# Preparation of the token loop: projections ahead of the next group's convolution, first loads of step sizes behind dt's stores

## The chip, the cores and the metric

The kernel runs on one core of a Trainium2 chip. The metric is the time of one execution in device microseconds (us). The engines have the names of the profile: PE (matmuls), DVE (VectorE), ACT (ScalarE), POOL (GpSimd) and SP (it issues the DMAs, in the order of its program). Each engine works through its own program in order and meets the others at semaphores.

## What is computed

Four layers, each an attention or scan block and a mixture of experts, over 8 sequences of 256 tokens of 128 features. The change lies in the fourth layer's first block, a selective scan:

```python
xz = x @ W_in
x_ssm, z = jnp.split(xz, 2, axis=-1)
xc = jnp.transpose(x_ssm, (0, 2, 1))
kern = conv_w[:, None, :]
xc = jax.lax.conv_general_dilated(xc, kern, (1,), [(d_conv - 1, 0)], feature_group_count=d_inner)
xc = xc + conv_b[None, :, None]
x_conv = jax.nn.silu(jnp.transpose(xc, (0, 2, 1)))
ssm = x_conv @ W_x
Bm = ssm[..., :d_state]
Cm = ssm[..., d_state:2 * d_state]
dt = jax.nn.softplus(ssm[..., -1:] + dt_bias)
A = -jnp.exp(A_log)
def step(h, inp):
    xt, Bt, Ct, dtt, det = inp
    A_bar = jnp.exp(A[None] * dtt[:, :, None])
    h = A_bar * h + dtt[:, :, None] * Bt[:, None, :] * xt[:, :, None]
    yt = jnp.einsum('bdn,bn->bd', h, Ct)
    return (h, yt)
```

The input of the block is normalized per token (mean and variance over the 128 features). Afterwards y + D * x_conv is multiplied by silu(z), projected by W_out, normalized and added to the stream.

## The kernel before

All eight blocks (a0, f0, a1, f1, a2, f2, a3, f3) lie in one program. The 2048 tokens are four groups of 512 (GROUPS), each of two sequences (PAIR) and four tiles of 128 tokens (TILES). SBUF is one arena, in which PLACE gives each buffer its byte per partition; buffers of different blocks share places.

Block a3 has two parts. The **preparation** (scan_tensor up to its first fill, scan_scalar, scan_pool, scan_vector, scan_queue) goes over the four groups. For each group:

- DVE makes the head: moments, then normalized rows (L252), with the power of the variance from POOL between them (L261). PE turns the rows into bank 7 (head_tensor, L267), ACT copies them into a padded buffer (padded_head, L1084).
- PE does the convolution as four shifted matmuls for each half of the 256 channels (conv, L1096), W_in being folded into the taps, and z (L1104). ACT takes each of the four results through Silu (silus, L1239 and L1244).
- PE projects (projections): B and the value v under dt (L1116), x_conv turned to tokens (L1124), C (L1129, in bank 7 as the head). ACT copies C (c_raw, L1254).
- DVE and ACT make softplus: v_col (L1370), left = v + bias (L1380), mag (L1385), ACT's Exp (L1257) and Ln (L1259), and on DVE dt (L1412) and u = x_conv * dt (L1414).
- dt and u are each cut into three bf16 parts, a rounding and a remainder in turn. For dt ACT rounds (L1266) and DVE takes the remainder (L1421); for u POOL does both (cast L1321, subtract L1324).
- SP stores z, x_conv * D, B, the three parts of dt (L1537) and the three of u (L1541) to DRAM. Buffers are doubled; semaphores st0 and st1 count the stores of even and odd groups.

PE's order before is conv(0), and then for each group: head and convolution of g+1, projections of g. In projections a wait (L1126) holds C until the padded head of g+1 has left bank 7. On ACT the order of a turn is padded head and Silus of g+1, then C, Exp, Ln and dt's roundings of g. On DVE the head of g+1 stands ahead of the softplus of g. On POOL the head of g+1 stands ahead of u's roundings of g.

Behind the preparation, SP waits for all stores (L1544), then loads the step sizes of the first 16 tokens (bring_dt, 12 DMAs, L1551), then the operands of the drive (bring_drive, L1560 and L1564). With the step sizes PE fills two PSUM banks at a time with arguments (fill_two, L1147), ACT takes their Exp into the decay buffer (decays, L1281): 32 fills are the first chunk. ACT waits for all stores ahead of the first, because the decay buffers lie over the preparation's buffers.

The **token loop** then goes over the 256 tokens on DVE: state times decay (L1448), plus the drive B * u, which PE puts into PSUM (drive, L1163; L1455); PE reads out with C (L1177). Beside it the next chunk's decays are made.

Of the kernel before, what the change touches and what calls it, by code (L numbers as in the profile page):

```python
# [15 lines left out]
SEQ = 256  # L16
# [3 lines left out]
TILES = GT // P  # L20
# [35 lines left out]
    "a3_alog": 172032, "a3_winx": 172544, "ap_parts": 173568,  # L56
    "pos_b": 176640, "a1_bias3": 178176, "a1_last3": 178960, "a1_one3": 179232, "ones_row": 179488,
    "a3_wc": 180288, "a3_wz": 184384, "a3_wx": 185408, "a3_skip": 186464, "a3_dtb": 187488,
    "tmp": 0, "b_left": 32768,
    "xpad": 69632, "xc_t": 73984, "u_parts": 82176, "dt_parts": 94464, "b_parts": 106752, "zs": 112896, "xd": 121088,  # L60
    "decay": 0, "a_stat": 131072, "dt_mov": 147456, "u_mov": 155648, "b_stat": 163840,
    "c_stat": 167936, "c_raw": 176192, "h": 180288, "gated": 188480, "gated_t": 189504, "xd_in": 190528, "zs_in": 191552,
    "a3_wout": 192576,
# [40 lines left out]
def build(nc, t, out):  # L104

    ctx = ExitStack()
    with ctx:
# [777 lines left out]
        def moe_vector(dve, k, g, last):  # L885
# [102 lines left out]
            if k == "f0":  # L988
# [7 lines left out]


        SS_SEMS = ("pads", "in_psum", "in_act", "proj_psum", "c_raw", "v", "chain", "sp_vec", "sp_act", "b_round", "b_left",
                   "dt_round", "dt_left", "u_steps", "st0", "st1", "a_moved", "x_moved", "c_zero",
                   "dt_in0", "dt_in1", "dt_in2", "dt_in3", "u_in0", "u_in1", "rows_in", "arg", "decay", "ah", "h", "b", "y", "cs",  # L1000
                   "t_chain", "gated", "gt_psum", "gt", "proj", "t_var", "t_rstd", "t_norm", "t_add")
        ss = {s: sem(f"a3_{s}") for s in SS_SEMS}
# [20 lines left out]
        XS_MOVED = 16 * GROUPS  # L1023
        XS_BACK = XS_MOVED + 16 * NSEQ
        CHAIN = 3
        STORES = 2 + PAIR + 2 * PARTS

        ap_scr = nc.dram_tensor("ap_scr", [PARTS, 2, DI, P], BF16).ap()
        bp_scr = nc.dram_tensor("bp_scr", [2, PAIR, PARTS, SEQ, 2, P], BF16).ap()
# [57 lines left out]
        def scan_tensor(pe):  # L1087
# [20 lines left out]
            def projections(g):  # L1108
                q = g % 2
                pe.wait_ge(ss["in_act"], in_psum(g, "x1"))  # L1110
                if g:
                    pe.wait_ge(ss["v"], g)
                    pe.wait_ge(ss["b_left"], 2 * (g - 1) + 1)
                for i in range(TILES):
                    for h in range(HALVES):
                        m = pe.matmul(bank[:, 6, i * 65:(i + 1) * 65], xc_t[:, q, h, i * P:(i + 1) * P], w["a3_wx"][:, h, 0:65],  # L1116
                                      start=h == 0, stop=h == 1)
                m.then_inc(ss["proj_psum"], 1)
                if g:
                    pe.wait_ge(ss["sp_vec"], softplus(g - 1, "u"))  # L1120
                for i in range(TILES):
                    for h in range(HALVES):
                        lo = (i % 2) * DI + h * P
                        m = pe.transpose(bank[:, 4 + i // 2, lo:lo + P], xc_t[:, q, h, i * P:(i + 1) * P], ident[:, :])  # L1124
                m.then_inc(ss["proj_psum"], 1)
                pe.wait_ge(normed_t_ready, unit_no("a3", min(g + 1, GROUPS - 1)) + 1)  # L1126
                for b in range(PAIR):
                    for h in range(HALVES):
                        m = pe.matmul(bank[b * N_STATE:(b + 1) * N_STATE, 7, 0:SEQ], w["a3_wx"][:, h, 65:65 + N_STATE],  # L1129
                                      xc_t[:, q, h, b * SEQ:(b + 1) * SEQ], start=h == 0, stop=h == 1)  # L1130
                m.then_inc(ss["proj_psum"], 1)
# [62 lines left out]
            pe.wait_ge(ss["pads"], 4)  # L1194
            conv(0)
            for g in range(GROUPS):
                if g + 1 < GROUPS:
                    if g:
                        pe.wait_ge(ss["c_raw"], g)
                    head_tensor(pe, unit_no("a3", g + 1), 7)  # L1200
                    conv(g + 1)
                projections(g)

            pe.wait_ge(ss["in_act"], in_psum(GROUPS - 1, "x1"))
            for f in range(0, FILLS, 2):
# [25 lines left out]
        def scan_scalar(act):  # L1231
# [15 lines left out]
            silus(0)  # L1247
            for g in range(GROUPS):
                q = g % 2
                if g + 1 < GROUPS:  # L1250
                    padded_head(act, g + 1)
                    silus(g + 1)
                act.wait_ge(ss["proj_psum"], projected(g, "c"))
                act.activation(c_raw[:, g, :], bank[:, 7, 0:SEQ], ACT.Copy).then_inc(ss["c_raw"], 1)  # L1254
                left, mag, one, log = (tmps[:, q, n, :] for n in range(4))
                act.wait_ge(ss["sp_vec"], softplus(g, "mag"))
                act.activation(mag, mag, ACT.Exp, scale=-1.0).then_inc(ss["sp_act"], 1)  # L1257
                act.wait_ge(ss["sp_vec"], softplus(g, "w1"))
                act.activation(log, one, ACT.Ln).then_inc(ss["sp_act"], 1)  # L1259
                for part in range(PARTS):  # L1260
                    act.wait_ge(ss["sp_vec"], softplus(g, "dt"))
                    if part:
                        act.wait_ge(ss["dt_left"], 2 * g + part)
                    elif g >= 2:
                        act.wait_ge(ss[f"st{q}"], 16 * STORES * (g // 2))
                    act.activation(dt_parts[:, q, part * TILES:(part + 1) * TILES, :], left.rearrange("p (i d) -> p i d", d=DI), ACT.Copy)\  # L1266
                       .then_inc(ss["dt_round"], 1)

            def decays(f):
                c, k = divmod(f, FILLS)  # L1270
                act.wait_ge(ss["arg"], f + 1)
                if k == 0:
                    if c >= 2:
                        act.wait_ge(ss["h"], 2 * CH * (c - 1))
                    else:
                        for q in range(2):
                            act.wait_ge(ss[f"st{q}"], 16 * STORES * 2)
                dg, kb = fill_place(f)
                k8 = dg * (FILLS // QD) + kb
                to = decay[c % 2].rearrange("p a t d u -> p (a t) (d u)")[:, :, 16 * k8:16 * (k8 + 1)].rearrange("p x (d u) -> p x d u", u=2)  # L1280
                act.activation(to, bank[:, f % 2, :].rearrange("p (d x u) -> p x d u", d=8, u=2), ACT.Exp).then_inc(ss["decay"], 1)  # L1281
# [20 lines left out]
        def scan_pool(pool):  # L1302
# [6 lines left out]
            for g in range(GROUPS):  # L1309
                q = g % 2  # L1310
                if g + 1 < GROUPS:
                    head_pool(pool, unit_no("a3", g + 1))
                left = tmps[:, q, 1, :].rearrange("p (i d) -> p i d", d=DI)
                pool.wait_ge(ss["sp_vec"], softplus(g, "u"))
                if g >= 2:
                    pool.wait_ge(ss[f"st{q}"], 16 * STORES * (g // 2))
                for part in range(PARTS):
                    to = u_parts[:, q, part * TILES:(part + 1) * TILES, :]
                    if part:
                        pool.wait_ge(ss["u_steps"], u_step(g, f"left{part - 1}"))  # L1320
                    pool.tensor_copy(to, left).then_inc(ss["u_steps"], 1)  # L1321
                    if part < PARTS - 1:
                        pool.wait_ge(ss["u_steps"], u_step(g, f"round{part}"))
                        pool.tensor_tensor(left, left, to, ALU.subtract).then_inc(ss["u_steps"], 1)  # L1324
# [181 lines left out]
        def scan_queue(sp, load):  # L1506
# [7 lines left out]
            for dg in range(QD):  # L1514
                for i in range(PARTS):
                    lo = QUAD * dg + 6 * i
                    sp.dma_start(a_stat[lo:lo + 6, :, :], ap_scr[i, :, dg * 64:(dg + 1) * 64, :].rearrange("b d n -> b (d n)")[None, :, :]
                                 .to_broadcast([PARTS, 2, 64 * P])).then_inc(ss["a_moved"], 16)

            sp.wait_ge(steps["f2"], GROUPS * STEPS["f2"])  # L1520
            rows = xs_scr.rearrange("(g t p) d -> g p t d", t=TILES, p=P)
            for g in range(GROUPS):
                sp.dma_start(rows[g], stream[:, g * TILES:(g + 1) * TILES, :]).then_inc(ss["x_moved"], 16)
            for g in range(GROUPS):
                q, (pg, pp), done = g % 2, divmod(g, 2), ss[f"st{g % 2}"]
                tiles_of = lambda scr: scr[g * GT:(g + 1) * GT, :].rearrange("(t p) d -> p t d", p=P)
                sp.wait_ge(ss["in_act"], in_psum(g, "z1"))
                sp.dma_start(tiles_of(zs_scr), zs[:, q, :, :]).then_inc(done, 16)
# [6 lines left out]
                for part in range(PARTS):  # L1535
                    sp.wait_ge(ss["dt_round"], PARTS * g + part + 1)
                    sp.dma_start(dtp_scr[part, :, :, g, :].rearrange("b (i p) d -> p (b i) d", p=P),  # L1537
                                 dt_parts[:, q, part * TILES:(part + 1) * TILES, :]).then_inc(done, 16)
                for part in range(PARTS):
                    sp.wait_ge(ss["u_steps"], u_step(g, f"round{part}"))  # L1540
                    sp.dma_start(up_scr[pg, part, :, :, pp, :].rearrange("b (i p) d -> p (b i) d", p=P),  # L1541
                                 u_parts[:, q, part * TILES:(part + 1) * TILES, :]).then_inc(done, 16)
            for q in range(2):
                sp.wait_ge(ss[f"st{q}"], 16 * STORES * 2)  # L1544

            def bring_dt(c, dg):
                if c:
                    sp.wait_ge(ss["arg"], FILLS * (c - 1) + 16 * (dg // 2 + 1))
                for i in range(PARTS):
                    lo = QUAD * dg + 6 * i  # L1550
                    sp.dma_start(dt_mov[lo:lo + 6, :, :], dtp_scr[:, :, c * CH:(c + 1) * CH, :, dg * 64:(dg + 1) * 64].rearrange("j b t a d -> (j b) (t a) d"))\  # L1551
                      .then_inc(ss[f"dt_in{dg}"], 16)

            def bring_drive(sc):
                if sc >= 2:
# [16 lines left out]
                for to, scr in ((xd_in, xd_scr), (zs_in, zs_scr)):  # L1572
                    sp.dma_start(to, scr.rearrange("(s c t) d -> c s t d", s=NSEQ, c=NCH)[c]).then_inc(ss["rows_in"], 16)

            for dg in range(QD):
                bring_dt(0, dg)
            for sc in range(2):
                bring_drive(sc)
            sp.wait_ge(ss["x_moved"], XS_MOVED)
# [387 lines left out]
```

## Time and profile before

| | us |
|---|---|
| median of 3 runs | 2449.52 |
| lowest and highest run | 2442.83, 2450.09 |
| the profiled execution | 2450.01 |
| its span, first to last instruction | 2448.1 |
| preparation of a3, in the span | 1316 to 1455 |
| first step of the token loop on DVE | 1495.86 |
| granted TensorE clock, mean of the span | 0.758 of 2.4 GHz |

Over the whole span PE is busy for 2009.7 us, DVE for 1449.5, ACT for 892.3 and POOL for 213.9. Each row of the trace in order of time has a start and a duration, the engine, the line, the operation and the tiles, the number of instructions merged, and in brackets the idle time ahead of it with what ended it. Times are counted from the start of the span.

### The profile page before, as it was taken

What the parts mean: (1) busy time and instruction counts of PE and PEld (TensorE: products, weight loads), DVE (VectorE), ACT (ScalarE), POOL (GpSimd) and SP (SyncE); (2) the same over time, 40 slices, a digit from 0 to 9 for tenths busy, and PEclk for the clock granted to TensorE, in tenths of its full rate; (3) what the DMA queues carried; (4) which work ended last, traced back from release to release, by engine and by line L of the source; (5) the groups of instructions that cost most, each with busy time, mean ns of one, the idle gap of its engine ahead of it and who ended that gap; (6) DMA issues with size and microseconds to landing.
All of it is one profiled execution on the core that took longest, in us unless ns stands there. A gap on an engine that the chain in (4) does not pass through costs nothing.

```text
span 2448.1 us, 41915 instructions
## 1 busy us (share of the span) xinstructions
PE 2009.7 (82%) x15732; PEld 1266.7 (52%) x15732; DVE 1449.5 (59%) x3752; ACT 892.3 (36%) x1505; POOL 213.9 (9%) x215
## 2 busy tenths in 40 slices
PE   2699976687875677899997438999999999979996
PEld 1477753455553444567775224444444444437775
DVE  5843335655565455422334555999999999953332
ACT  1444423333432333443432234444444434313331
POOL 0400000000000000000001330001010101000000
PEclk9899987777887677899999665555555555569998
DMA  6000022212002122100001333111211111110000
GB/s 244 0 1 0 0 48 47 57 37 40 2 0 54 41 57 57 47 1 0 0 0 35 90 104 51 44 44 39 46 41 43 40 45 42 35 75 1 0 0 17
DMA packets 173102, 93.31 MB, mean 38 GB/s; under 512 B 90032, under 2 KB 166752, under 8 KB 172128
## 3 DMA queue, kind: packets, MB, share of 16 engines
q1 hardware_dynamic: 171432, 91.08, 15.1%
q8 instruction: 90, 1.47, 0.3%
q10 hardware_dynamic: 1536, 0.40, 0.1%
q14 instruction: 44, 0.36, 0.0%
HBM read 68.09 MB, written 22.96 MB: 37 GB/s over the span
## 4 chain that ended last, share of the span: by engine, by line
PE 43%; issue 33%; DVE 15%; ACT 3%; POOL 2%; DMA 2%; SPq 1%; ACTq 0%; POOLq 0%; DVEq 0%
PE bank L815 10%; PE bank L798 9%; PE bank L1177 5%; PE bank L1147 5%; DVE arena L1455 4%; DVE arena L1448 4%; PE bank L1163 3%; DMA arena<-arena 2%; PE bank L1096 2%; ACT arena L1281 1%; PE bank L466 1%; DVE arena L490 1%; PE bank L522 1%; PE bank L567 1%; POOL rstd L261 1%
## 5 line engine op out<-in xcount | busy, mean ns | idle before, releaser
L815 PEld LDWEIGHTS bank<-arena 128*128 128x128 f32 x3520 | 422.1, 198 | 58.0 <-issue 40.7
L815 PE MATMUL bank<-arena 128*128 128x128 f32 x3520 | 427.7, 282 | 16.4 <-DVE y L983 14.6
L1281 ACT ACTIVATE arena<-bank 128x512 f32<-128x512 f32 x512 | 277.9, 595 | 390.1 <-PE bank L1147 390.1
L798 PE MATMUL bank<-normed_t,arena 128*128 128x512 f32 x896 | 408.7, 605 | 7.3 <-DVE arena L926 4.4
L1448 DVE TENSOR_TENSOR arena<-arena 128x512 f32<-128x512 f32 x512 | 330.9, 692 | 80.6 <-ACT arena L1281 46.0
L980 DVE SCALAR_TENSOR_TENSOR y<-bank,gates,y 128x128 f32<-128x128 f32 x480 | 135.2, 344 | 354.0 <-PE bank L815 352.3
L1147 PEld LDWEIGHTS bank<-arena 18*128 18x128 bf16 x4096 | 201.7, 115 | 254.9 <-ACT arena L1281 184.1
L1455 DVE TENSOR_TENSOR arena<-bank,arena 128x512 f32<-128x512 f32 x512 | 330.2, 691 | 0.0
L1147 PE MATMUL bank<-arena 18*128 18x64 bf16 x4096 | 275.9, 281 | 58.8 <-DMA arena<-dtp_scr 32.9
L1177 PE MATMUL bank<-arena 128*32 128x256 f32 x2048 | 276.8, 634 | 2.1 <-DVE arena L1455 2.1
L798 PEld LDWEIGHTS bank<-normed_t,arena 128*128 128x128 f32 x896 | 166.9, 194 | 188.4 <-issue 175.2
L872 ACT ACTIVATE arena<-bank,f_b 128x512 f32<-128x512 f32 x256 | 174.3, 687 | 246.2 <-PE bank L798 245.3
L490 DVE TENSOR_REDUCE arena<-bank 128x2 f32<-128x512 f32 (+1 forms) x256 | 148.2, 620 | 145.9 <-PE bank L469 87.5
L1163 PE MATMUL bank<-arena 18*128 18x256 bf16 x1024 | 217.6, 401 | 18.9 <-DVE arena L1455 17.3
L624 ACT ACTIVATE arena<-bank 128x512 f32<-128x512 f32 (+1 forms) x256 | 131.4, 545 | 148.7 <-PE bank L534 80.8
L874 ACT ACTIVATE arena<-bank 128x512 f32<-128x512 f32 x176 | 103.4, 598 | 174.8 <-PE bank L798 174.7
L466 PE MATMUL bank<-arena 96*128 96x256 bf16 (+1 forms) x512 | 106.7, 308 | 73.5 <-DVE arena L490 35.5
L522 PE MATMUL bank<-arena 99*128 99x256 bf16 x256 | 86.9, 339 | 78.2 <-DMA arena<-arena 78.2
L1163 PEld LDWEIGHTS bank<-arena 18*128 18x128 bf16 x1024 | 86.1, 108 | 51.1 <-DVE arena L1455 38.9
L267 PE MATMUL bank<-ident,normed 128*128 128x128 f32 x132 | 27.4, 327 | 97.8 <-DVE normed L252 97.8
L1177 PEld LDWEIGHTS bank<-arena 128*32 128x32 f32 x2048 | 51.4, 140 | 107.5 <-issue 92.2
L466 PEld LDWEIGHTS bank<-arena 96*128 96x128 bf16 x512 | 41.4, 108 | 126.1 <-DVE arena L490 79.5
(266 smaller groups left out, 2000.7 us busy)
## 6 DMA issues: line engine op xcount, KB each, us to landing
arena<-q_scr SPq DMA_DIRECT2D x48, 192.0 KB
arena<-k_scr SPq DMA_DIRECT2D x48, 192.0 KB
arena<-dtp_scr SPq DMA_DIRECT2D x192, 48.0 KB
arena<-up_scr SPq DMA_DIRECT2D x128, 72.0 KB
arena<-bp_scr SPq DMA_DIRECT2D x128, 36.0 KB
arena<-in_f_up SPq DMA_DIRECT2D x2, 2048.0 KB
arena<-in_f_down SPq DMA_DIRECT2D x2, 2048.0 KB
q_scr<-arena SPq DMA_DIRECT2D x8, 384.0 KB, 2.6
```

The costliest lines, as they stand in the source:

```text
L466: i = pe.matmul(to[:, j, 0:keys], q_stack[rows, h0 + j, b, qt * P:(qt + 1) * P], k_stack[rows, h0 + j, b, 0:keys], start=not (k == "a2" an ...
L490: dve.tensor_reduce(mh_max[:, 2 * b + qt, 0, h0:h0 + 2], scores, AX_X, ALU.max, negate=True)\
L798: pe.matmul(bank[:, u % 4, :], up[:, u * P:(u + 1) * P], normed_t[:, :], start=True, stop=True)\
L815: m = pe.matmul(bank[:, 4 + i % 2, t_ * D:(t_ + 1) * D], hidden(k, i, f, slice(t_ * P, (t_ + 1) * P)), down[:, (h0 + f) * D:(h0 + f + 1) * ...
L872: m = act.activation(hidden(k, i, f), bank[:, u % 4, :], func, bias=w[f"{k}_b1"][:, u:u + 1])
L980: m = dve.scalar_tensor_tensor(y[:, t_, :], part, gates[:, t_, gate:gate + 1], y[:, t_, :], ALU.mult, ALU.add)
L1147: m = pe.matmul(bank[:, n, dd * 64:(dd + 1) * 64], a_stat[rows, kb * 8 + dd, :], dt_mov[rows, :, kb * 8 + dd].rearrange("r (t a) -> r a t" ...
L1163: m = pe.matmul(bank[:, 2 + pg + 2 * (s_ % 2), pp * DI:(pp + 1) * DI], b_stat[rows, sc % 2, 2 * tq + pp, :], u_mov[rows, sc % 2, 2 * tq + ...
L1177: m = pe.matmul(bank[QUAD * pair:QUAD * (pair + 1), 6 + c % 2, 0:DI], c_flat[:, lo:lo + QUAD], hstate[:, s_ % 2, pair, :], start=tt == 0, ...
L1281: act.activation(to, bank[:, f % 2, :].rearrange("p (d x u) -> p x d u", d=8, u=2), ACT.Exp).then_inc(ss["decay"], 1)
L1448: dve.tensor_tensor(hstate[:, s_ % 2, of, :], hstate[:, (s_ + 1) % 2, of, :], decay[c % 2][:, of, tt // 2, :, tt % 2], ALU.mult)\
L1455: dve.tensor_tensor(now, bank[:, 2 + n + 2 * (s_ % 2), :].rearrange("p (a d) -> p a d", d=DI), now, ALU.add)\
```

## The change

projections(g) moves ahead of the head and convolution of g+1 on PE, which now wait for C's copy of g (c_raw); the wait in projections goes. On ACT, C's copy comes first, then the padded head of g+1, Exp and Ln of g, the Silus of g+1, and dt's roundings of g. The stores of u get semaphores of their own (st_u0, st_u1). In the last group SP waits for all other stores, issues the loads of step sizes, and only then stores u. The first chunk's decays wait for st0 and st1, the second chunk's for st_u0 and st_u1; for that the buffers have other places in the arena: those stored under st lie under the first decay buffer, tmp, u_parts and xpad under the second.

```diff
-    "tmp": 0, "b_left": 32768,
-    "xpad": 69632, "xc_t": 73984, "u_parts": 82176, "dt_parts": 94464, "b_parts": 106752, "zs": 112896, "xd": 121088,
+    "xc_t": 0, "zs": 8192, "xd": 16384, "b_parts": 24576, "dt_parts": 30720, "b_left": 55296,
+    "tmp": 65536, "u_parts": 98304, "xpad": 122880,
...
-        STORES = 2 + PAIR + 2 * PARTS
+        STORES = 2 + PAIR + PARTS
...
                 m.then_inc(ss["proj_psum"], 1)
-                pe.wait_ge(normed_t_ready, unit_no("a3", min(g + 1, GROUPS - 1)) + 1)
...
             for g in range(GROUPS):
+                projections(g)
                 if g + 1 < GROUPS:
-                    if g:
-                        pe.wait_ge(ss["c_raw"], g)
+                    pe.wait_ge(ss["c_raw"], g + 1)
                     head_tensor(pe, unit_no("a3", g + 1), 7)
                     conv(g + 1)
-                projections(g)
...
+                act.wait_ge(ss["proj_psum"], projected(g, "c"))
+                if g == 0:
+                    act.wait_ge(ss["a_moved"], AP_MOVED)
+                act.activation(c_raw[:, g, :], bank[:, 7, 0:SEQ], ACT.Copy).then_inc(ss["c_raw"], 1)
                 if g + 1 < GROUPS:
                     padded_head(act, g + 1)
-                    silus(g + 1)
-                act.wait_ge(ss["proj_psum"], projected(g, "c"))
-                act.activation(c_raw[:, g, :], bank[:, 7, 0:SEQ], ACT.Copy).then_inc(ss["c_raw"], 1)
...
                 act.activation(log, one, ACT.Ln).then_inc(ss["sp_act"], 1)
+                if g + 1 < GROUPS:
+                    silus(g + 1)
...
-                            act.wait_ge(ss[f"st{q}"], 16 * STORES * 2)
+                            act.wait_ge(ss[f"st_u{q}" if c else f"st{q}"], 16 * (PARTS if c else STORES) * 2)
...
-                    pool.wait_ge(ss[f"st{q}"], 16 * STORES * (g // 2))
+                    pool.wait_ge(ss[f"st_u{q}"], 16 * PARTS * (g // 2))
...
+                if g == GROUPS - 1:
+                    for n in range(2):
+                        sp.wait_ge(ss[f"st{n}"], 16 * STORES * 2)
+                    for dg in range(QD):
+                        bring_dt(0, dg)
                 for part in range(PARTS):
                     sp.wait_ge(ss["u_steps"], u_step(g, f"round{part}"))
                     sp.dma_start(up_scr[pg, part, :, :, pp, :].rearrange("b (i p) d -> p (b i) d", p=P),
-                                 u_parts[:, q, part * TILES:(part + 1) * TILES, :]).then_inc(done, 16)
+                                 u_parts[:, q, part * TILES:(part + 1) * TILES, :]).then_inc(u_done, 16)
             for q in range(2):
-                sp.wait_ge(ss[f"st{q}"], 16 * STORES * 2)
+                sp.wait_ge(ss[f"st_u{q}"], 16 * PARTS * 2)
...
-            for dg in range(QD):
-                bring_dt(0, dg)
```

## Rows read from the trace of the kernel before

**Rows 1.** Stretches: length, busy us of PE, PEld, DVE, ACT, POOL; granted clock, DMA share, GB/s

```profile
1316.00:1455.00 139.00, 63.18 (x236) 36.79 (x236) 78.20 (x127) 47.34 (x53) 42.28 (x28) 0.68 0.32 94
1363.00:1368.00 5.00, 4.96 (x6) 2.19 (x7) 0.00 (x0) 1.28 (x1) 0.00 (x0) 0.50 0.00 0
```

**Rows 2.** Waits, 1316 to 1500: waiter, releaser, us in total, times, longest

```profile
DVE arena L1448 <- ACT arena L1281: 46.0, 1, 46.0
DVE v_col L1370 <- PE bank L1116: 45.7, 3, 16.1
...
PE bank L1147 <- DMA arena<-dtp_scr: 32.9, 2, 31.3
```

**Rows 3.** PE in order of time: convolution (L1096), z (L1104)

```profile
1316.15 9.54 PE L1096 MATMUL bank<-arena 128*128 128x512 f32 x16 [7.10 <-POOL arena L1306]
1325.53 1.89 PE L1104 MATMUL bank<-arena 128*128 128x256 f32 x8
...
1328.59 7.14 PE L1096 MATMUL bank<-arena 128*128 128x512 f32 x16 [0.74 <-ACT arena L1084]
...
1363.04 10.00 PE L1096 MATMUL bank<-arena 128*128 128x512 f32 x16 [0.69 <-ACT arena L1084]
```

**Rows 4.** ACT in order of time: second and third group, and dt's last copy

```profile
1337.49 0.60 ACT L1244 ACTIVATE arena<-bank 128x512 f32<-128x512 f32 x1 [0.27 <-PE bank L1104]
...
1362.39 0.60 ACT L1084 ACTIVATE arena<-bank 128x512 f32<-128x512 f32 x1 [5.89 <-PE bank L267]
...
1374.80 0.60 ACT L1244 ACTIVATE arena<-bank 128x512 f32<-128x512 f32 x1 [0.27 <-PE bank L1104]
1378.45 0.38 ACT L1254 ACTIVATE arena<-bank 128x256 f32<-128x256 f32 x1 [3.06 <-PE bank L1129]
1378.85 1.28 ACT L1257 ACT_TABLE_LOAD   x1
1380.15 1.06 ACT L1257 ACTIVATE arena<-arena 128x1024 f32<-128x1024 f32 x1
...
1399.70 0.60 ACT L1084 ACTIVATE arena<-bank 128x512 f32<-128x512 f32 x1 [5.90 <-PE bank L267]
...
1448.83 1.06 ACT L1266 ACTIVATE arena<-arena 128x1024 bf16<-128x1024 f32 x1 [3.12 <-DVE arena L1421]
```

**Rows 5.** DVE in order of time: heads, softplus, remainders

```profile
1319.07 0.87 DVE L231 BATCH_NORM_STATS2 stats<-stream 128x6 f32<-128x128 f32 x4
...
1321.96 1.12 DVE L252 TENSOR_SCALAR normed<-stream,mean,rstd 128x128 f32<-128x128 f32 x4 [1.13 <-POOL rstd L261]
...
1360.71 1.11 DVE L252 TENSOR_SCALAR normed<-stream,mean,rstd 128x128 f32<-128x128 f32 x4 [1.12 <-POOL rstd L261]
1376.53 0.16 DVE L1370 COPY v_col<-bank 128x4 f32<-128x4 f32 x1 [14.71 <-PE bank L1116]
...
1378.32 1.22 DVE L1385 SCALAR_TENSOR_TENSOR arena<-arena 128x1024 f32<-128x1024 f32 x1
...
1387.27 1.22 DVE L1421 TENSOR_TENSOR arena<-arena 128x1024 f32<-128x1024 f32 x1
1389.66 2.99 DVE L1421 TENSOR_TENSOR arena<-arena 128x1024 f32<-128x1024 f32 x1 [1.18 <-ACT arena L1266]
...
1440.94 1.23 DVE L1412 SCALAR_TENSOR_TENSOR arena<-arena 128x1024 f32<-128x1024 f32 x1
```

**Rows 6.** POOL in order of time: u's first cast, first subtract, last cast

```profile
1387.41 1.96 POOL L1321 CAST arena<-arena 128x1024 bf16<-128x1024 f32 x1 [26.74 <-DVE arena L1414]
1389.46 2.12 POOL L1324 TENSOR_TENSOR arena<-arena 128x1024 f32<-128x1024 f32 x1
...
1395.84 1.04 POOL L1321 CAST arena<-arena 128x1024 bf16<-128x1024 f32 x1
```

**Rows 7.** SP's DMA queue in order of time: the first loads of step sizes

```profile
1455.30 8.26 SPq L1551 DMA_DIRECT2D arena<-dtp_scr  x12
```

**Rows 8.** DMA issues: line, count, KB each, median us from issue to landing

```profile
dtp_scr<-arena SPq DMA_DIRECT2D x12, 256.0 KB, 2.3
```

More of the change, by code:

```diff
@@ L998, in build @@
         SS_SEMS = ("pads", "in_psum", "in_act", "proj_psum", "c_raw", "v", "chain", "sp_vec", "sp_act", "b_round", "b_left",
-                   "dt_round", "dt_left", "u_steps", "st0", "st1", "a_moved", "x_moved", "c_zero",
+                   "dt_round", "dt_left", "u_steps", "st0", "st1", "st_u0", "st_u1", "a_moved", "x_moved", "c_zero",
                    "dt_in0", "dt_in1", "dt_in2", "dt_in3", "u_in0", "u_in1", "rows_in", "arg", "decay", "ah", "h", "b", "y", "cs",
@@ L1518, in scan_queue, with bring_dt @@
                                  .to_broadcast([PARTS, 2, 64 * P])).then_inc(ss["a_moved"], 16)
+            def bring_dt(c, dg):
+                if c:
+                    sp.wait_ge(ss["arg"], FILLS * (c - 1) + 16 * (dg // 2 + 1))
+                for i in range(PARTS):
+                    lo = QUAD * dg + 6 * i
+                    sp.dma_start(dt_mov[lo:lo + 6, :, :], dtp_scr[:, :, c * CH:(c + 1) * CH, :, dg * 64:(dg + 1) * 64].rearrange("j b t a d -> (j b) (t a) d"))\
+                      .then_inc(ss[f"dt_in{dg}"], 16)
             sp.wait_ge(steps["f2"], GROUPS * STEPS["f2"])
@@ L1524, in scan_queue @@
             for g in range(GROUPS):
-                q, (pg, pp), done = g % 2, divmod(g, 2), ss[f"st{g % 2}"]
+                q, (pg, pp), done, u_done = g % 2, divmod(g, 2), ss[f"st{g % 2}"], ss[f"st_u{g % 2}"]
                 tiles_of = lambda scr: scr[g * GT:(g + 1) * GT, :].rearrange("(t p) d -> p t d", p=P)
@@ L1541, in scan_queue @@
                     sp.dma_start(up_scr[pg, part, :, :, pp, :].rearrange("b (i p) d -> p (b i) d", p=P),
-                                 u_parts[:, q, part * TILES:(part + 1) * TILES, :]).then_inc(done, 16)
+                                 u_parts[:, q, part * TILES:(part + 1) * TILES, :]).then_inc(u_done, 16)
             for q in range(2):
-                sp.wait_ge(ss[f"st{q}"], 16 * STORES * 2)
[L1546 to L1552, printed above, removed]
+                sp.wait_ge(ss[f"st_u{q}"], 16 * PARTS * 2)
             def bring_drive(sc):
```

## The prediction

> **What bounds the kernel now.** I read the span and the clock first, then the table of stretches, the waits, and the engines in order of time, always for the preparation of the token loop. It takes 139 us of the 2448.1, and no engine fills it: PE is busy for 63, DVE for 78, ACT for 47, POOL for 42 [rows 1]. Three waits explain that [rows 2]: DVE's softplus stands 45.7 us over three groups until PE's projections arrive, PE stands 32.9 us for step sizes coming from DRAM, and then DVE stands 46.0 us while ACT makes the first decays. So the preparation is one chain, and what shortens it moves everything behind it forward by as much: the token loop doesn't begin until those decays are there.
>
> One group's turn, from the end of the normalized rows of one group to the next, is 37.31 us: it is the distance between the padded heads of two groups. In it the reader is to see a strict alternation: normalize, turn and pad the next group (ACT at 1362.39), its convolution (10.00 us), the projections of the group before, whose softplus starts only then on DVE (1376.53), rounding of dt and u, next head [rows 3 to 6]. DVE has nothing during the convolution, PE nothing during the softplus.
>
> **The change, part by part.**
> *Order on PE.* projections(g) now precede the turn and convolution of g+1. PE has the same instructions. Group g+1's projections are then done while DVE still works on group g, so DVE may go from the normalized rows straight into the next softplus. What is late next? I lay a turn out from t = 0, the end of L252 on DVE, with g = 1 (all its durations from one turn of before).
> - ACT: padded head ends at 1.17 (1362.39+0.60 against L252's 1360.71+1.11), convolution starts at 1.22, the last of the four Silus ends 12.36 behind that when the convolution begins at the low clock (1363.04 to 1374.80+0.60), so at 13.6 [rows 3 to 5].
> - DVE: v_col to the end of mag takes 3.01 (1376.53 to 1378.32+1.22), so 3.1. ACT's Exp of mag needs that and one table load of 1.28 behind the padded head (2.5): it starts at 3.1. From Exp's start to u's first rounding on POOL is 7.26 (1380.15 to 1387.41), to dt 5.97: dt at 9.1, POOL from 10.4 [rows 4 to 6].
> - The moved Silus of g+1 stand ahead of dt's copies in ACT's queue. The copy that could start at 9.1 starts at 13.6: 4.5 us lost, and behind it wait DVE's first remainder (L1421), the second copy, the second remainder and, on DVE, the next head.
> - POOL and DVE meet here. A first cast on POOL takes 1.96, the third 1.04; it begins 0.14 behind an L1421 of 1.22. The second L1421 starts 0.20 behind a POOL subtract of 2.12 and takes 2.99 in place of 1.22: it ends 1.07 behind the subtract [rows 5, 6]. So they exclude each other, and unhindered POOL needs 3 x 1.04 + 2 x 2.12 and gaps of 0.08, 7.7 us. With the copies late, its first cast and subtract run free (to 13.6). L1421 at 14.7 either precedes the second subtract or waits for it; followed to the end, the second L1421 is over at 19.1 or 20.35. I take 19.75.
> - Moments, rstd on POOL and normalization take 4.01 without disturbance (1319.07 to 1321.96+1.12) [rows 5]. The next t = 0 is at 23.7. PE's projections end 16.6 behind the old zero, 7 us early, and cost nothing.
>
> The Trainium skill ("SBUF — State Buffer", "Who interferes with whom") has a rule that speaks against the late copies: a DVE operation with two SBUF inputs and a GpSimd operation that reads SBUF block each other fully, and who issues first wins. The trace agrees, with the 2.99 in place of 1.22 [rows 5]. Without such an exclusion the second L1421 would be over at 14.7 + 1.2 + 1.1 + 1.2 = 18.2, the turn 22.2, and the sum below some 4 us larger (rival 2).
>
> *First turn.* The first convolution's last z matmul ends at 1327.42, 1.73 behind the convolution. L1116 takes 1.76 (1363.04 + 10.00 + 1.73 to v_col at 1376.53), so softplus starts at 1329.1. The c copy follows 1.92 behind (1378.45 against 1376.53), 0.4 long, until 1331.5; turn and padded head, 0.6 each, end at 1332.8. This convolution finds PE warm: 7.14 and Silus to 9.5 behind its start (1328.59 to 1337.49+0.60). Exp is held by the padded head and its table load (5.0 behind the start), dt's copy by Silu until 13.3. By the same bookkeeping the next rows are normalized 25.1 behind the start, at 1354.2 [rows 3 to 6]. One table load more than before (Silu for group 1) lies in the wait for the convolution; without that cover it is 1.28.
>
> *Sum of the loop.* 1354.2 + 23.7 = 1377.9 for the third; there is no head after that, so the last softplus starts 19.75 later, 1397.65. ACT still has dt's third copy, c and a table load (to 22.6), Exp starts at 22.87, dt is ready 5.97 later: 1377.9 + 28.84 = 1406.7. Before, it was ready at 1442.17 [rows 5]. Gain 35.4. The last group's own rounding is as before: dt's last copy ends 7.72 later, 1414.45 in place of 1449.89 [rows 4].
>
> *First loads.* Before, the 12 loads of step sizes start at 1455.30, 5.41 behind dt's last copy, because u's three stores were waited for too [rows 7]. Now they wait for dt's last store alone. The stores land a median 2.3 us after issue [rows 8], so 2.4 behind the copy: 1416.85. Gain 3.0 more. ACT's wait ahead of the first decay drops u in the same way.
>
> *Moved past.* On SP u's three stores are now queued behind the 12 loads (8.26 us of issue), and the drive's loads behind the stores' landing: 1425.1, up to 3 us of issue, 2.3 of landing as for dt, so 1430.5 against 1463.6 (1455.30+8.26) before. The drive is not needed before the last fill, 40.6 us behind the loads' start (DVE starts at 1495.86), at 1457.4: 27 us of cover [rows 2, 7, 8]. The cost is nothing; bounds are 0 and, if each store had to let all 12 loads (8.26) pass once more, 3 x 8.26 = 25, still inside the cover.
>
> *Places in SBUF, two semaphores more, one PE wait less.* No row shows a duration that depends on an address. I bound them at ±0.5 us together and take 0. The second chunk's decays wait for u's stores, 40 us later.
>
> Sum: 35.4 + 3.0 = 38.4. The profiled execution took 2450.01 us, so 2411.6; its distance to the median of the runs (2449.52) is 0.5, but one of three was 2442.83. I say 2411.5.
>
> **Rivals.**
> 1. *The convolution stays at the low clock* in the second and third turn. The stretch from 1363 to 1368 has a granted clock of 0.50 [rows 1] (1.2 GHz), after 20 us without matmuls; my sum has the warm-up of that row, after a gap of 8. Twice the warm 7.14 and z's 1.73 end the Silus at 1.22 + 14.3 + 3.5 + 0.6 = 19.6; two copies and two L1421 then end at 24.2, 4.5 more per turn: 9 in all, 2420.5. Against it: the first convolution, after 7.10 us of idle time, took 9.54, less than the 10.00 of my sum [rows 3].
> 2. *DVE and POOL don't collide in the new order,* because the late remainders fall between POOL's steps: three turns of 1.5 less, and 2407. For it: POOL's first three steps are over when the first remainder comes. Against it: both subtracts of POOL are long, and only one of the remainders can miss them [rows 6].
> 3. *The moved loads bring nothing:* the first fills wait for something else. Only the 35.4 remain: 2414.6. Against it: PE's wait names just these loads.
> 4. *Slower than before:* the softplus of g+1 waits for its projections after all, because convolution and projections are now behind c's copy, and that stands behind dt's third copy on ACT. Place: L1370. Where nothing overlaps, a turn is 1.2 + 12.4 + 3.7 of projections + 10.3 + 9.5 + 2.2 = 39.3 and more with the lost 4.5, 43.8: 6.5 over 37.31, three times, less the 3.0 of the loads: 2466.5. It begins to decide once projections end 7 us later than I lay out; slower than before needs 20.7. PE's rows leave no room for that.
>
> **How the numbers follow.** My layout 0.66, rival 1 0.14, rival 2 0.10, rival 3 0.06, rival 4 0.02, and 0.02 for a gain that vanishes in another way. The likeliest is 2411.5; its own bounds are 19.1 or 20.35 per turn, the ±0.5 and the 7 us by which the runs of before differ. The range reaches below rival 2 by a part of that spread, to 2403, and to rival 1, 2420.5. 0.3% (7 us) is what can be told from no change: faster 0.96, same 0.02, slower 0.02.
>
> **What would show it.** Distance between padded heads near 23.7 in place of 37.31 (right), over 27 (rival 1 or 4); v_col on DVE directly behind L252 with no wait for L1116; dt's first copy right behind the fourth Silu; second L1421 over near 19.75; the loads of step sizes starting 2.4 behind dt's last copy; DVE's first L1448 at 1457.4, still ended by ACT and not by a drive's load; the token loop as long as before. I am wrong if L1370 waits for PE, if turns are not shorter than 30, or if the token loop grows.

## The result and the profile after

The changed kernel takes 2409.09 us (median of 4 runs, 2402.26 to 2410.34) against 2449.81 (median of 4, 2442.83 to 2450.81): a ratio of 0.9834 with a 95% interval of 0.9808 to 0.9860. That is 40.7 us faster; forecast were 2411.5 and a range of 2403 to 2420.5.

The profiled execution took 2410.34 us, its span is 2408.5. To see what the change did I use one **stretch**: from the first convolution matmul of the block to DVE's first token step. Before, it is 1495.86 - 1316.15 = 179.71 us [rows 3, and the first step in the table of the time before]; after, 1456.66 - 1317.88 = 138.78. The difference is 40.9. The block itself begins 1.7 later in this profile, and what follows the first step takes 951.8 in place of 952.2, so the span is 39.6 shorter. What lies ahead of the block is the same code in all profiles of this study, and yet the block's first convolution begins anywhere from 1307.5 to 1320.6; the stretch doesn't see that.

PE after, in order of time (start, duration, line, operation, idle time ahead and what ended it); for the four engines the lines of the changed kernel are one to three off those of before, for SP up to 25:

```profile
1317.88 9.27 PE L1096 MATMUL bank<-arena 128*128 128x512 f32 x16 [7.10 <-POOL arena L1307]
...
1328.71 1.90 PE L1116 MATMUL bank<-arena 128*128 128x65 f32 x16
...
1334.34 7.14 PE L1096 MATMUL bank<-arena 128*128 128x512 f32 x16 [0.69 <-ACT arena L1084]
...
1354.68 1.15 PE L267 MATMUL bank<-ident,normed 128*128 128x128 f32 x4 [7.84 <-DVE normed L252]
1356.52 8.74 PE L1096 MATMUL bank<-arena 128*128 128x512 f32 x16 [0.69 <-ACT arena L1084]
...
1366.82 1.90 PE L1116 MATMUL bank<-arena 128*128 128x65 f32 x16
```

The projections of a group (L1116) now follow its convolution at once, and PE stands idle only for the rows of the next group: 7.84 us ahead of L267, where it was 20.11 before:

```profile
1361.20 1.15 PE L267 MATMUL bank<-ident,normed 128*128 128x128 f32 x4 [20.11 <-DVE normed L252]
```

ACT after, in the second turn:

```profile
1355.87 0.60 ACT L1084 ACTIVATE arena<-bank 128x512 f32<-128x512 f32 x1 [3.05 <-PE bank L267]
1356.48 1.28 ACT L1256 ACT_TABLE_LOAD   x1
1358.25 1.06 ACT L1256 ACTIVATE arena<-arena 128x1024 f32<-128x1024 f32 x1 [0.48 <-DVE arena L1386]
...
1367.02 0.60 ACT L1242 ACTIVATE arena<-bank 128x512 f32<-128x512 f32 x1 [0.26 <-PE bank L1104]
1367.51 1.05 ACT L1267 ACTIVATE arena<-arena 128x1024 bf16<-128x1024 f32 x1
...
1378.52 0.60 ACT L1084 ACTIVATE arena<-bank 128x512 f32<-128x512 f32 x1 [3.05 <-PE bank L267]
```

The distance between padded heads is 22.65 (1355.87 to 1378.52), 37.31 before [rows 4]; dt's first copy (L1267) starts on the heels of the fourth Silu. DVE in the same turn, and its first token step:

```profile
1354.18 1.12 DVE L252 TENSOR_SCALAR normed<-stream,mean,rstd 128x128 f32<-128x128 f32 x4 [1.12 <-POOL rstd L261]
1355.21 0.16 DVE L1371 COPY v_col<-bank 128x4 f32<-128x4 f32 x1
...
1368.59 1.28 DVE L1422 TENSOR_TENSOR arena<-arena 128x1024 f32<-128x1024 f32 x1 [3.12 <-ACT arena L1267]
1371.05 2.99 DVE L1422 TENSOR_TENSOR arena<-arena 128x1024 f32<-128x1024 f32 x1 [1.18 <-ACT arena L1267]
...
1377.87 0.15 DVE L1371 COPY v_col<-bank 128x4 f32<-128x4 f32 x1
...
1456.66 1.29 DVE L1449 TENSOR_TENSOR arena<-arena 128x512 f32<-128x512 f32 x2 [43.03 <-ACT arena L1282]
```

v_col has no idle time ahead of it any more (14.71 before [rows 5]). The second remainder still takes 2.99, beside POOL's second subtract, which began 0.20 earlier:

```profile
1370.85 2.12 POOL L1325 TENSOR_TENSOR arena<-arena 128x1024 f32<-128x1024 f32 x1
```

And SP's queue at the end of the preparation:

```profile
1407.10 6.99 SPq L1546 DMA_DIRECT2D dtp_scr<-arena  x3
1416.07 8.11 SPq L1526 DMA_DIRECT2D arena<-dtp_scr  x12
1424.23 1.74 SPq L1555 DMA_DIRECT2D up_scr<-arena  x3
1428.69 0.78 SPq L1566 DMA_DIRECT2D arena<-up_scr  x1
```

dt's last copy on ACT ends at 1413.71, the loads of step sizes (L1526) start 2.36 behind it, 5.41 before [rows 4, 7]; u's stores and the drive's loads come behind them.

### The profile page after: what moved, and what is told of

The parts are those of the page before. It is cut to its first block, busy times and chain, and to the rows that moved or that the text cites. A ratio compares the mean times of both kernels' runs of the same rounds, so it can differ in the third digit from the quotient of the medians.

```text
span 2408.5 us, 41919 instructions
## 1 busy us (share of the span) xinstructions
PE 2006.1 (83%) x15732; PEld 1264.0 (52%) x15732; DVE 1441.2 (60%) x3752; ACT 893.2 (37%) x1506; POOL 213.7 (9%) x215
## 4 chain that ended last, share of the span: by engine, by line
PE 45%; issue 33%; DVE 14%; DMA 2%; ACT 2%; POOL 2%; SPq 1%; ACTq 0%; POOLq 0%; DVEq 0%
PE bank L815 10%; PE bank L798 9%; PE bank L1176 6%; PE bank L1146 6%; PE bank L1162 4%; DVE arena L1456 3%; DVE arena L1449 3%; DMA arena<-arena 2%; ACT arena L1282 1%; PE bank L466 1%; DVE arena L490 1%; PE bank L1096 1%; PE bank L522 1%; PE bank L567 1%; POOL rstd L261 1%
## 5 line engine op out<-in xcount | busy, mean ns | idle before, releaser
L815 PEld LDWEIGHTS bank<-arena 128*128 128x128 f32 x3520 | 420.5, 197 | 58.0 <-issue 40.7
L261 POOL TENSOR_TENSOR rstd<-var_eps,minus_half 128x4 f32<-128x4 f32 x33 | 33.3, 1010 | 710.9 <-DVE var_eps L240 710.9
```

What stands on the lines that cost most here:

```text
L815: m = pe.matmul(bank[:, 4 + i % 2, t_ * D:(t_ + 1) * D], hidden(k, i, f, slice(t_ * P, (t_ + 1) * P)), down[:, (h0 + f) * D:(h0 + f + 1) * ...
```

## The experiments

All start from the changed kernel but e3. Their stretches and turns (from the padded head of g = 2 to that of g = 3, each from one profile):

| | stretch | turn | time, median |
|---|---|---|---|
| before | 179.71 | 37.31 | 2449.81 |
| after | 138.78 | 22.65 | 2409.09 |
| e1 order only | 142.24 | 22.70 | 2410.0 |
| e2 loads only | 176.23 | 37.20 | 2443.96 |
| e3 places only | 179.75 | 37.23 | 2454.4 (one run) |
| e4 short subtracts | 132.74 | 22.13 | 2400.74 (one run) |
| e5 dt's copy first | 137.38 | 21.98 | 2408.44 |
| e6 head early | 143.06 | 24.62 | 2406.87 |
| e7 both | 142.69 | 24.63 | 2408.31 |
| e8 head early, short subtracts | 132.43 | 20.79 | 2400.68 (one run) |
| e9 u's subtracts on DVE | 131.77 | 20.86 | 2395.26 |
| e10 head inside | 132.60 | 20.92 | 2398.28 |

The times carry the 13 us by which the block's start moves between executions, and the runs of before that were taken beside them have medians from 2446.14 to 2449.81; verdicts below rest on stretches and turns. With the new order (all rows of the table but before, e2 and e3), the convolution in this turn takes between 8.74 us (after) and 10.05 us (e4), so a difference of about 1 us between two turns that the convolution and its Silus bound isn't clear of it.

**e1, e2, e3: the parts of the change one by one.** e1 puts the loads back behind all stores, e2 puts PE's and ACT's order back (the cut below shows PE's part), e3 takes the kernel before and gives it the new places.

```diff
# e1
-                if g == GROUPS - 1:
-                    for n in range(2):
-                        sp.wait_ge(ss[f"st{n}"], 16 * STORES * 2)
-                    for dg in range(QD):
-                        bring_dt(0, dg)
...
+            for dg in range(QD):
+                bring_dt(0, dg)
# e2
-                projections(g)
                 if g + 1 < GROUPS:
...
                     conv(g + 1)
+                projections(g)
```

> The changed kernel with the loads of step sizes back behind all stores, u's three among them (order of PE and ACT as changed). Stretch looked at: from the first convolution matmul to DVE's first token step; 179.7 us before, 138.8 after. Theory (order and loads add up; the loads were worth 5.41 - 2.36 = 3.05): 141.8, time some 2412. Rival (the early loads are worth nothing, the fills wait for something else): 138.8. Rival (the two only work together): well over 145.

> The changed kernel with PE's and ACT's old order; only loads, semaphores and places are new. Theory: the stretch from the first convolution to the first token step is 179.7 - 3.05 = 176.7, time some 2446.5. Rival (loads worth nothing): 179.7. Rival (the gain of the loads comes only when POOL isn't behind): other than 3 by more than 1 either way.

> The kernel before with nothing but the new places in the arena. Theory (an address costs no time): stretch 179.7, within 0.5. Rival (part of the gain is the places): under 178.5, with DVE's or POOL's operations shorter than before.

e1 has 142.24 and e2 176.23. Start and end of the stretch, first in e1, then in e2:

```profile
1310.61 9.46 PE L1096 MATMUL bank<-arena 128*128 128x512 f32 x16 [7.18 <-POOL arena L1307]
...
1452.85 1.29 DVE L1449 TENSOR_TENSOR arena<-arena 128x512 f32<-128x512 f32 x2 [46.28 <-ACT arena L1282]
```

```profile
1312.59 9.32 PE L1096 MATMUL bank<-arena 128*128 128x512 f32 x16 [7.09 <-POOL arena L1308]
...
1488.82 1.29 DVE L1450 TENSOR_TENSOR arena<-arena 128x512 f32<-128x512 f32 x2 [42.97 <-ACT arena L1283]
```

The loads are worth 3.46 on top of the new order and 3.48 without it, the order 37.5 in either pair. The two add up, as the theory had it. Of the 3.5, 3.06 are the moved start: 5.42 (e1) and 5.41 (before) against 2.36 (after and e2) behind dt's last copy. The rest, some 0.4, isn't accounted for. SP's queue of e1, with dt's last copy ending at 1406.66:

```profile
1407.08 3.00 SPq L1550 DMA_DIRECT2D up_scr<-arena  x3
1412.08 3.16 SPq L1526 DMA_DIRECT2D arena<-dtp_scr  x5
```

e3 has 179.75 against 179.71: in these two profiles the places cost and bring nothing.

**e4: is the long remainder POOL's doing?** u's subtracts on POOL work on one channel in 256; u's second and third part are not the reference's.

```diff
-                        pool.tensor_tensor(left, left, to, ALU.subtract).then_inc(ss["u_steps"], 1)
+                        pool.tensor_tensor(left[:, :, 0:1], left[:, :, 0:1], to[:, :, 0:1], ALU.subtract).then_inc(ss["u_steps"], 1)
```

> The changed kernel with POOL's subtracts cut to one channel in 256 (u's second and third part are then not what they should be); casts as they are. Theory (DVE's remainders stand behind POOL's subtracts): the long remainders, 2.99 and 3.00, fall to about 1.25 or, behind a cast, at most 2.3; the turn between padded heads falls from 22.65 to about 21, the stretch from 138.8 to about 130 (2.9 in the first turn, 1.75 in each of two, 1.2, and 1.75 in the last group). Rival (the long remainders have a cause of their own): they stay at 2.99, the stretch at 138.8 to within 1.

DVE of e4, the two remainders:

```profile
1365.68 1.22 DVE L1422 TENSOR_TENSOR arena<-arena 128x1024 f32<-128x1024 f32 x1 [4.43 <-ACT arena L1267]
1368.09 1.23 DVE L1422 TENSOR_TENSOR arena<-arena 128x1024 f32<-128x1024 f32 x1 [1.18 <-ACT arena L1267]
```

1.23 in place of 2.99: the cause is shown. The stretch came to 132.74, not 130, and the turn to 22.13, not 21. In this run the convolution of that turn took 10.05 (8.74 after): the granted clock stayed at 0.50 for 5.9 us behind its start, in place of 3.3. So dt's first copy started 13.5 behind the normalized rows in place of 12.2. With short subtracts DVE's first remainder waits 4.43 for that copy, which stands behind the Silus; so the Silus bound the turn here, and the two costs cover each other in part. No run takes away both and nothing else; e9 comes nearest.

**e5: do the Silus hold the turn?** dt's first copy goes between the two Silus of x, where ACT waits for the convolution's second half anyway.

```diff
                     act.activation(xc_t[:, q, h, :], bank[:, h, :], ACT.Silu, bias=w["a3_convb"][:, h:h + 1]).then_inc(ss["in_act"], 1)
+                    if h == 0 and between is not None:
+                        between()
```

> The changed kernel with dt's first copy on ACT between the two Silus of x (before: behind all four). Theory (POOL's roundings and their collisions with DVE bound the turn, not the Silus ahead of dt): turn between padded heads 22.3 in place of 22.65, stretch from first convolution to first token step 138 to 139 (138.8 before the edit). Rival (the 4.5 us by which Silu holds dt are what the turn lasts longer): turn near 19.5, stretch near 131.

The stretch fell by 1.40 and the turn by 0.67, the turn before it by 0.70 (22.18 to 21.48): a little more than the theory allowed (it had the stretch at 138 to 139), a fifth of what the rival wanted. POOL of e5 in that turn:

```profile
1366.96 1.96 POOL L1330 CAST arena<-arena 128x1024 bf16<-128x1024 f32 x1 [11.39 <-DVE arena L1423]
1369.00 2.13 POOL L1333 TENSOR_TENSOR arena<-arena 128x1024 f32<-128x1024 f32 x1
1371.20 1.91 POOL L1330 CAST arena<-arena 128x1024 bf16<-128x1024 f32 x1
1373.19 2.14 POOL L1333 TENSOR_TENSOR arena<-arena 128x1024 f32<-128x1024 f32 x1
1375.39 1.04 POOL L1330 CAST arena<-arena 128x1024 bf16<-128x1024 f32 x1
1376.53 1.01 POOL L261 TENSOR_TENSOR rstd<-var_eps,minus_half 128x4 f32<-128x4 f32 x1
```

The power of the next head (L261) starts 0.1 behind u's last cast, with no wait for DVE: POOL bounds this turn. Where the remainders come early, POOL's casts wait for them and take 1.9 again. The last group gains little too: its softplus starts 2.1 earlier behind the normalized rows than after, but now stands beside POOL's roundings, and its four L1389, the sums v + bias (L1381 after, 1.50), take 1.9 longer:

```profile
1395.61 3.43 DVE L1389 TENSOR_SCALAR arena<-arena,v_col 128x256 f32<-128x256 f32 x4
```

**e6, e7: the head ahead of the remainders.** DVE makes the head of g+2 right behind u of g, POOL its power ahead of u's roundings; e7 adds e5's edit.

```diff
+            head_of(1)
             for g in range(GROUPS):
-                if g + 1 < GROUPS:
-                    dve.wait_ge(xt_ready, unit_no("a3", g) + 1)
...
                 softplus_in(g)
                 softplus_out(g)
# in softplus_out, behind u
+                if g + 2 < GROUPS:
+                    head_of(g + 2)
```

> The changed kernel with the head of g+2 on DVE right behind u of g (ahead of the remainders) and its power on POOL ahead of u's roundings of g. Theory (behind the head, ACT's own chain is next: convolution, Silus, dt's copies, C, padded head, table load): turn 21 to 22 in place of 22.65, stretch 136 to 138. Rival (the head's 4 us simply leave the turn): turn 18.7, stretch near 131. Rival (u's roundings now start 2.8 late and collide more): turn and stretch longer than 22.65 and 138.8.

> Both edits of the two runs before together. Theory (POOL's end and ACT's chain were the two covers of each other): turn near 17 to 18, stretch near 128 to 130, time near 2399. Rival (one of them is still left): turn 20 to 21, stretch 133 to 136.

Both missed: 143.06 and 142.69, longer than without the edits, with turns of 24.6. e6's second rival had the sign, but not the place. DVE of e6:

```profile
1369.38 6.55 DVE L252 TENSOR_SCALAR normed<-stream,mean,rstd 128x128 f32<-128x128 f32 x4 [1.12 <-POOL rstd L261]
1375.85 1.21 DVE L1431 TENSOR_TENSOR arena<-arena 128x1024 f32<-128x1024 f32 x1
```

and POOL beside it:

```profile
1369.30 1.04 POOL L1323 CAST arena<-arena 128x1024 bf16<-128x1024 f32 x1
1370.41 2.13 POOL L1326 TENSOR_TENSOR arena<-arena 128x1024 f32<-128x1024 f32 x1
1372.61 1.04 POOL L1323 CAST arena<-arena 128x1024 bf16<-128x1024 f32 x1
1373.73 2.12 POOL L1326 TENSOR_TENSOR arena<-arena 128x1024 f32<-128x1024 f32 x1
```

The four normalizations, 1.11 us together when alone, take 6.55, as long as two casts and two subtracts of POOL with their gaps: each waits for one whole operation of POOL, however short it is itself.

**e8: the early head without POOL's subtracts.** e6 with e4's edit (again u's second and third part are not the reference's).

> The kernel with the early head (e6_head_early, turn 24.62, stretch 143.06) and POOL's subtracts cut to one channel in 256 (u's second and third part are then not what they should be). There the four normalizations took 6.55 us in place of 1.11, each as long as one POOL operation. Theory (the early head itself is a gain, its normalization standing between POOL's roundings makes it a loss): the four take 2 to 4 us, turn 19 to 20, stretch 128 to 131, well under the 132.7 of the short subtracts alone. Rival (the early head loses for ACT's order, not for POOL): stretch no shorter than 137.

The four normalizations take 2.72, as the theory had it, and the turn falls from 24.62 to 20.79, above the forecast 19 to 20. The stretch is 132.43, above the 128 to 131, and not to be told from e4's 132.74. The rival falls. What bounds the turn now is, by the trace, ACT's order, as the first theory of e6 said; no run moves C's copy to test it. PE of e8:

```profile
1372.50 1.12 PE L267 MATMUL bank<-ident,normed 128*128 128x128 f32 x4 [4.17 <-ACT arena L1251]
```

The rows of the next group are normalized, but the turn on PE waits 4.17 us until ACT has copied C, which stands behind dt's third copy.

**e9, e10: a version that collides less.** DVE takes u's two subtracts, in the last group behind dt's remainders; dt's first copy is early as in e5. e10 also puts the moments of g+2 behind u and the normalization behind u's first subtract.

```diff
# POOL
-                    if part < PARTS - 1:
-                        pool.wait_ge(ss["u_steps"], u_step(g, f"round{part}"))
-                        pool.tensor_tensor(left, left, to, ALU.subtract).then_inc(ss["u_steps"], 1)
# DVE, behind u
+                if g < GROUPS - 1:
+                    for part in range(PARTS - 1):
+                        sub_u(part)
+                        sub_dt(part)
+                else:
+                    for part in range(PARTS - 1):
+                        sub_dt(part)
+                    for part in range(PARTS - 1):
+                        sub_u(part)
```

> The changed kernel with dt's first copy early as in e5_dt_copy_first, and u's two subtracts on DVE in place of POOL (POOL keeps the three casts; in the last group DVE takes dt's remainders ahead of u's). Theory (2.1 us on POOL that lock DVE out are replaced by 1.2 on DVE): turn 21.4 in place of 21.98, stretch 132 to 133.5 in place of 137.4, of which 2 in the last group. Rival (DVE's four operations in a row become the bound): stretch 137 or more.

> As e9_dve_subtracts, with the moments of group g+2 right behind u of g and its normalization behind u's first subtract (POOL makes the power between the first and the second cast). Theory: the next softplus starts behind the remainders, turn 19.5 to 20.5, stretch 129 to 132, time some 2401. Rival (the casts and the power hold DVE's small operations as in e6_head_early): turn 21.5 or more, stretch 133 or more.

e9 has 131.77, just under its forecast, and a turn of 20.86. DVE of e9, remainders of u (L1426) and dt (L1433):

```profile
1354.52 1.23 DVE L1426 TENSOR_TENSOR arena<-arena 128x1024 f32<-128x1024 f32 x1 [1.14 <-POOL arena L1330]
1355.66 1.22 DVE L1433 TENSOR_TENSOR arena<-arena 128x1024 f32<-128x1024 f32 x1
1357.81 1.23 DVE L1426 TENSOR_TENSOR arena<-arena 128x1024 f32<-128x1024 f32 x1 [0.93 <-POOL arena L1330]
1358.95 1.22 DVE L1433 TENSOR_TENSOR arena<-arena 128x1024 f32<-128x1024 f32 x1
```

None is long. The ratio to the kernel before is 0.9787 (0.9767 to 0.9807), median 2395.26 of 5 runs; the stretch is 7.0 shorter than the changed kernel's, and that is what can be credited to the edit, since the block also began 10 us earlier in its profile. Of the 7.0, 1.4 are what e5 gave alone; how the other 5.6 divide between the subtracts on DVE and the order in the last group no run shows. e10 has 132.60 and 20.92, between theory and rival: its normalizations take 1.80, but PE again waits for ACT's copy of C, 4.29 us, and no gain over e9 is to be seen.

## Why the prediction was right, point by point

The mechanism came out as forecast: one chain, shortened in each turn by the new order and once by the loads. The sizes of single terms were off, in both directions.

- *One chain.* Right: the stretch fell by 40.9 and what follows the first token step by 0.4. The waits of v_col for PE's projections fell from 45.7 us in three groups [rows 2] to 5.8 in one.
- *First turn, normalized 25.1 behind the softplus's start.* 24.66 (1330.64 to 1354.18+1.12). Counted from the convolution, 37.42 in place of 38.05.
- *Turn 23.7.* 22.66 (v_col 1355.21 to 1377.87). The term that was too large is the convolution: I took the 10.00 of a convolution behind 20 us without matmuls [rows 3], and after a gap of 7.84 it took 8.74, in the next turn, after 6.72, 9.36. Its Silus ended 12.3 behind the normalized rows, not 13.6; the second remainder 18.7, not 19.75. It doesn't follow the convolution one for one: in the next turn the Silus ended 0.6 later, at 12.9, and the second remainder again at 18.7, because POOL's second subtract was over at 17.7 in both (1370.85 + 2.12, and 1392.63 + 2.98 in the next). The rest of the turn held: moments, power and normalization 3.98, as the 4.01 forecast.
- *End of dt 28.84 behind the third normalization.* 28.04: the second remainder ended 1.0 earlier, as in the turn, and the softplus behind it was 0.2 slower. Together 0.6 + 1.05 + 0.8 = 2.5: the loop gave 37.9, where 35.4 was forecast.
- *What the sum held without saying so.* In the last group of the kernel before, the four sums v + bias (L1380) stood beside POOL's roundings and took 4.28 in place of 1.13; after, they took 1.50:

```profile
1430.42 4.28 DVE L1380 TENSOR_SCALAR arena<-arena,v_col 128x256 f32<-128x256 f32 x4
```

```profile
1397.01 1.50 DVE L1381 TENSOR_SCALAR arena<-arena,v_col 128x256 f32<-128x256 f32 x4
```

  So 2.8 of the loop's 37.9 are a collision that the new order happens to miss for the most part. The layout took the undisturbed 1.13 from another group without asking where POOL would be; that it came out near was not argued, and in that sense is luck: in e5 the same four take 3.43 again.
- *The moved Silus cost 4.5 us.* The copy waited less: in the two full turns it started 3.3 and 3.9 behind the end of dt, the last Silu having ended earlier than laid out. And e5 shows that only 0.7 lies on the path of a turn; POOL covers the rest. The sum had both in it and was not hurt; read as a price of the Silus it would mislead.
- *DVE and POOL exclude each other.* Shown by e4; rival 2, no collision, falls with the 2.99 after.
- *First loads 3.0.* 3.05 at their start; e1 and e2 give 3.5 each, with 0.4 that isn't accounted for. Rival 3 falls.
- *Moved past.* The drive's loads start at 1428.69 (forecast 1430.5), and DVE's first step comes 40.59 behind the loads of step sizes (forecast 40.6), ended by ACT. Free, as said.
- *Places.* Nothing (e3).
- *Rival 1, the low clock throughout.* The granted clock of the second turn's convolution rises while it runs:

```profile
1358.00:1359.00 1.00, 1.00 (x2) 0.34 (x1) 1.00 (x2) 0.75 (x1) 0.00 (x0) 0.50 0.67 214
1359.00:1360.00 1.00, 1.00 (x3) 0.40 (x2) 1.00 (x3) 0.98 (x2) 0.00 (x0) 0.61 0.06 22
1360.00:1361.00 1.00, 1.00 (x4) 0.51 (x3) 1.00 (x3) 0.99 (x2) 0.00 (x0) 1.00 0.73 251
```

  (Stretches of 1 us of the changed kernel, columns as [rows 1].) It goes from 0.50 (1.2 GHz) to 1.00 some 3.3 us behind the convolution's start, where before it was still at 0.50 between 1363 and 1368 [rows 1], 5 us behind its start.
- *Rival 4, a serial turn.* No v_col of a turn waits for L1116 behind the first.

The forecast time was 2411.5. The stretch gained 2.5 more than the 38.4 of the sum, nearly all of it in the loop. The profiled execution, 2410.34, shows only 1.3 of that against the 2411.6 of the sum, because the block began 1.7 later. That the median, 2409.09, lies 2.4 below the forecast is in part chance: the four runs lie between 2402.26 and 2410.34, and the block's start moves by more than the difference.

## What to carry to other kernels

When a loop alternates between engines, move the part that feeds the slow chain ahead of the part that feeds the next turn, and then lay the new turn out engine by engine: the gain is the old turn less the longest new chain, not the work that was moved. Ask of two costs in the new chain whether they cover each other, as Silus and POOL do here; taking one away then gives less than its size. And a wait for "all stores" is worth splitting by what the next load reads: 3 us for two more semaphores and other places for the buffers.

## What was not expected of the hardware

Small DVE operations beside a train of POOL operations get through one by one: four normalizations of 0.34 us waited for one POOL operation each and took 6.55 us in place of 1.11 (e6), 2.72 with short subtracts (e8). A single large DVE operation of 1.22 waits for one only (2.99). The trace of before had it already: L1380, four short operations beside POOL's roundings, took 4.28 in place of 1.13. So what is to run beside POOL on DVE had probably better be one long operation than several short ones. No run puts one long normalization in the place of the four, and the readings are of tensor_scalar and two-input tensor_tensor on f32 in SBUF alone.
